# A convolution, a bidirectional LSTM and an LSTM decoder: 128-row padding, one shared wait, a gate in PSUM

## The edit

The last block of the convolution's rows and weights, 64 of 128 rows, is filled up with zeros to 128 rows, in the gathered rows, their transposes, both parts and the weights. In the encoder's second half ScalarE signals the input gates on the semaphore that the forget product counts on, so that the scan has one wait in place of two. In the decoder ScalarE writes the forget gate into PSUM instead of SBUF; the forget product reads it there, and reads the cell state from a copy in SBUF that a new VectorE operation makes in each step, between the 32-bit hidden state and its low part.

```diff
@@ tiles and padding
-        rows = sb("rows", [P, LEAD, GK])
+        rows = sb("rows", [P, LEAD, NK * P])
...
-                    nc.gpsimd.indirect_dma_start(rows[:, q, :], None, table, ...)
+                    nc.gpsimd.indirect_dma_start(rows[:, q, 0:GK], None, table, ...)
...
+            v.memset(convw[GK - (NK - 1) * P:P, NK - 1, :], 0.0).then_inc(s_pad, 1)
+            v.memset(rows[:, :, GK:], 0.0).then_inc(s_pad, 1)
...
-            for m, k in ((slice(0, NK - 1), P), (slice(NK - 1, NK), D)):
-                v.tensor_scalar(cw_hi[0:k, m, :], convw[0:k, m, :], SW, None, ALU.mult).then_inc(s_cw, 1)
+            dve.wait_ge(s_pad, 2)
+            v.tensor_scalar(cw_hi[:], convw[:], SW, None, ALU.mult).then_inc(s_cw, 1)
...
@@ transposes, splits and products of the last block (the same in the lead and in the loop)
-                        nc.tensor.transpose(pB[0:D, 0:P], rows[:, q, (NK - 1) * P:GK], ident[:]).then_inc(e_t4, SEED)
+                        nc.tensor.transpose(pB[:, 0:P], rows[:, q, (NK - 1) * P:], ident[:]).then_inc(e_t4, SEED)
...
-                        nc.scalar.activation(rT_hi[0:D, q, 4 * P:5 * P], pB[0:D, 0:P], ACT.Copy, scale=SX).then_inc(e_hi4, SEED)
+                        nc.scalar.activation(rT_hi[:, q, 4 * P:5 * P], pB[:, 0:P], ACT.Copy, scale=SX).then_inc(e_hi4, SEED)
...
-                        low_rows(q, slice(4 * P, 5 * P), pB[0:D, 0:P], D, e_r4, SEED)
+                        low_rows(q, slice(4 * P, 5 * P), pB[:, 0:P], P, e_r4, SEED)
...
-                        rows_k = D if m == NK - 1 else P
-                        last = mm(pB[:, 2 * P:2 * P + D], (rT_hi[:, 1 - q, :], rT_hi[:, 1 - q, :], rT_lo[:, 1 - q, :])[k][0:rows_k, m * P:(m + 1) * P],
-                                  (cw_hi, cw_lo, cw_hi)[k][0:rows_k, m, :], start=(m, k) == (0, 0))
+                        last = mm(pB[:, 2 * P:2 * P + D], (rT_hi[:, 1 - q, :], rT_hi[:, 1 - q, :], rT_lo[:, 1 - q, :])[k][:, m * P:(m + 1) * P],
+                                  (cw_hi, cw_lo, cw_hi)[k][:, m, :], start=(m, k) == (0, 0))
@@ the encoder's second half: ScalarE's signal counts on the semaphore of the forget product
-                    act_step(0, s, zi[0], zf[0], af[0], ai[0], ao[0], n)
-                    act_step(1, s, zi[1], zf[1], af[1], ai[1], None, n)
+                    act_step(0, s, late, zi[0], zf[0], af[0], dp[0], ao[0], n)
+                    act_step(1, s, late, zi[1], zf[1], af[1], dp[1], None, n)
...
-                        cell(d, late, dp[d], ai[d], dc[d], n)
+                        cell(d, late, dp[d], None, dc[d], n, T // 2)
...
-                    dve.wait_ge(dp_, n * 2)
+                    dve.wait_ge(dp_, n * 2 - before)
@@ the decoder: forget gate in PSUM (bank z_f_b), the cell state read from a copy in SBUF
-            return (x[:, 0:2 * B].rearrange("p (b k) -> p b k", k=2), x[:, 2 * B:3 * B], x[:, 3 * B:4 * B])
+            return (x[:, 0:2 * B].rearrange("p (b k) -> p b k", k=2), x[:, 2 * B:3 * B], x[:, 3 * B:4 * B], x[:, 4 * B:5 * B])
-        own = [(cs[d][:], tc[d][:], h32[d][:]) for d in range(2)]
-        late = [cell_bank(pA), cell_bank(pB)]
+        own = [(cs[d][:], tc[d][:], h32[d][:], gf[d][:]) for d in range(2)]
+        late = [cell_bank(x)[0:3] + (gf[d][:],) for d, x in enumerate((pA, pB))]
...
-            a.activation(gf[d][:], z_f[d][:, k * B:(k + 1) * B], ACT.Sigmoid, scale=1 / S).then_inc(af_, 1)
+            a.activation(home[d][3], z_f[d][:, k * B:(k + 1) * B], ACT.Sigmoid, scale=1 / S).then_inc(af_, 1)
...
-                v.tensor_tensor(gfc[d][:, :, 1], gf[d][:], c_[:, :, 1], ALU.mult).then_inc(dp_, 1)
+                v.tensor_tensor(gfc[d][:, :, 1], home[d][3], (late if home is late else own)[d][0][:, :, 1], ALU.mult).then_inc(dp_, 1)
...
+            def keep(d, home):
+
+                v.tensor_copy(cs[d][:, :, 1], home[d][0][:, :, 1])
...
-            v.memset(decode[0][0], 0.0).then_inc(s_prep, 1)
+            v.memset(cs[0][:], 0.0).then_inc(s_prep, 1)
...
                         hidden(0, s, decode, dat, ddhi, ddh, n)
+                        keep(0, decode)
                         low(0, s, decode, ddh, ddlo, n)
```

More of the change, by code:

```diff
@@ L177, in tower @@
         s_cw = sem("s_cw")
+        s_pad = sem("s_pad")
         e_t4 = sem("e_t4")
@@ L302, in gather @@
                 chunk = k // 2 if k % 2 == 0 else NCH - 1 - k // 2
-                nc.gpsimd.indirect_dma_start(rows[:, lead_row[k], :], None, table,
+                nc.gpsimd.indirect_dma_start(rows[:, lead_row[k], 0:GK], None, table,
                                              bass.IndirectOffsetOnAxis(ap=idx[:, chunk:chunk + 1], axis=0)).then_inc(s_rows[lead_row[k]], 16)
@@ L339, in embed @@
                     pool.wait_ge(e_tr, SEED * (j + 7))
-                    nc.gpsimd.indirect_dma_start(rows[:, q, :], None, table, bass.IndirectOffsetOnAxis(ap=idx_c[:, q:q + 1], axis=0)).then_inc(s_rows[q], 16)
+                    nc.gpsimd.indirect_dma_start(rows[:, q, 0:GK], None, table, bass.IndirectOffsetOnAxis(ap=idx_c[:, q:q + 1], axis=0)).then_inc(s_rows[q], 16)
             def consts(k):
@@ L382, in place, with act_step @@
             return s % SEED if d == 0 else SEED - 1 - s % SEED
-        def act_step(d, s, zi_, zf_, af_, ai_, ao_, n):
+        def act_step(d, s, home, zi_, zf_, af_, ai_, ao_, n):
             a = nc.scalar
@@ L404, in act_cell @@
         def act_cell(d, home, at_, dc_, n):
-            c_, t_, _ = home[d]
+            c_, t_ = home[d][0:2]
             nc.scalar.wait_ge(dc_, n)
@@ L452, in gates @@
                 s, d = divmod(k, 2)
-                act_step(d, s % STEPS, zi[d], zf[d], af[d], ai[d], ao[d], i + s + 1)
+                act_step(d, s % STEPS, own, zi[d], zf[d], af[d], ai[d], ao[d], i + s + 1)
             def pair(i, t, n, x, prep=False, last=False):
@@ L486, in lead @@
                     act.wait_ge(e_conv, SEED * (j + 5))
-                nc.scalar.activation(rT_hi[0:D, q, 4 * P:5 * P], lead_t4[q][0:D, 0:P], ACT.Copy, scale=SX).then_inc(e_hi4, SEED)
+                nc.scalar.activation(rT_hi[:, q, 4 * P:5 * P], lead_t4[q][:, 0:P], ACT.Copy, scale=SX).then_inc(e_hi4, SEED)
                 act.wait_ge(e_tr, SEED * (j + 7))
@@ L536, in chunk @@
                     if steps:
-                        act_step(0, s, dzi, dzf, daf, dready, dao, i * STEPS + s + 1)
+                        act_step(0, s, decode, dzi, dzf, daf, dready, dao, i * STEPS + s + 1)
                     if first and s == 7:
@@ L700, in products @@
                 for m, k in PRODUCTS:
-                    rows_k = D if m == NK - 1 else P
-                    last = mm(dst, (rT_hi[:, q, :], rT_hi[:, q, :], rT_lo[:, q, :])[k][0:rows_k, m * P:(m + 1) * P],
-                              (cw_hi, cw_lo, cw_hi)[k][0:rows_k, m, :], start=(m, k) == (0, 0))
+                    last = mm(dst, (rT_hi[:, q, :], rT_hi[:, q, :], rT_lo[:, q, :])[k][:, m * P:(m + 1) * P],
+                              (cw_hi, cw_lo, cw_hi)[k][:, m, :], start=(m, k) == (0, 0))
                 last.then_inc(last_, SEED)
@@ L712, in lead @@
                     pe.wait_ge(e_split, SEED * (j + 5))
-                nc.tensor.transpose(lead_t4[q][0:D, 0:P], rows[:, buf, (NK - 1) * P:GK], ident[:]).then_inc(e_t4, SEED)
+                nc.tensor.transpose(lead_t4[q][:, 0:P], rows[:, buf, (NK - 1) * P:], ident[:]).then_inc(e_t4, SEED)
                 for m in range(NK - 1):
@@ L728, in _ @@
             pe.wait_ge(s_const, 2)
+            pe.wait_ge(s_pad, 2)
             for j in range(-LEAD, 0):
@@ L736, in _ @@
                     row.then_inc(s_row, 1)
-                    pe.wait_ge(s_cw, 4)
+                    pe.wait_ge(s_cw, 2)
                 if j == -3:
@@ L877, in _ @@
             dve.wait_ge(s_conv, 48)
-            for m, k in ((slice(0, NK - 1), P), (slice(NK - 1, NK), D)):
-                v.tensor_scalar(cw_hi[0:k, m, :], convw[0:k, m, :], SW, None, ALU.mult).then_inc(s_cw, 1)
[L880 to L883, removed]
+            dve.wait_ge(s_pad, 2)
+            v.tensor_scalar(cw_hi[:], convw[:], SW, None, ALU.mult).then_inc(s_cw, 1)
+            dve.wait_ge(s_cw, 1)
+            v.scalar_tensor_tensor(out=cw_lo[:], in0=convw[:], scalar=SW, in1=cw_hi[:], op0=ALU.mult, op1=ALU.subtract).then_inc(s_cw, 1)
             dve.wait_ge(s_small, 16)
@@ L959, in lead @@
                 dve.wait_ge(e_hi4, SEED * (j + 7))
-                low_rows(q, slice(4 * P, 5 * P), lead_t4[q][0:D, 0:P], D, e_r4, SEED)
+                low_rows(q, slice(4 * P, 5 * P), lead_t4[q][:, 0:P], P, e_r4, SEED)
                 if j >= -4:
@@ L988, in forget, with cell @@
             def forget(d, home, af_, dp_, n):
-                c_ = home[d][0]
                 dve.wait_ge(af_, n)
-                v.tensor_tensor(gfc[d][:, :, 1], gf[d][:], c_[:, :, 1], ALU.mult).then_inc(dp_, 1)
-            def cell(d, home, dp_, ai_, dc_, n):
```

(6 more changed lines are left out.)

## The computation

```python
def reference(x, emb, W, b, ...):                     # x: 16 x 512 token ids
    idx = clip(x[..., None] + arange(-4, 5), 0, 50256)   # 9 neighbouring ids
    h = einsum('btkh,ohk->bto', emb[idx], W) + b         # 9 x 64 = 576 inputs, 64 outputs
    n = layernorm(h)
    h_fwd = lstm(n @ Wf + bf, Uf)                        # last state, 128 wide
    h_bwd = lstm(n @ Wb + bb, Ub, reverse=True)
    rep = broadcast(concat([h_fwd, h_bwd]))              # the same at every step
    h = h + lstm(rep @ Wd + bd, Ud, return_sequences=True) @ Wo + bo
    # lstm step: i, f, g, o = split(x_t + h @ U)
    #   c = sigmoid(f) * c + sigmoid(i) * tanh(g);  h = sigmoid(o) * tanh(c)
    n = layernorm(h)
    return h + top2_mixture_of_6_experts(n)              # router 64-32-6, experts 64-64-64-64
```

## Baseline

| what | value |
|---|---|
| median time (3 runs) | 1808.14 us (1807.84 to 1809.61) |
| the profiled execution | 1808.19 us, span 1806.3 us |
| granted TensorE clock after the first 30 us | 0.50 of full speed: 1.2 GHz |
| 30 to 480 us (encoder, first half) | PE 439.87, DVE 417.30, ACT 343.75 busy of 450 us |
| 480 to 860 us (encoder, second half, up to about 935) | PE 296.78, DVE 310.31, ACT 254.53 busy of 380 us |
| 860 to 1806 us (decoder for the most part) | PE 796.83, DVE 700.72, ACT 481.31 busy of 946 us |
| chain of waits, 299 to 308.5 us | PE pB (products) 17.9%, z_igo_f 16.9%, z_igo_b 12.6%, pA (transposes) 9.9% |
| high part of the forward state in that stretch | written from 300.85 for 0.17 us |

### Profiler output for the unedited kernel

One profiled execution on the slowest core, in us unless ns is written; L12 is line 12 of the kernel. 1 busy time (PEld: TensorE's weight loads), 2 busy tenths in 40 slices (PEclk: granted clock), 3 DMA queues, 4 the chain that ended last, 5 costly groups with the idle time before them and its releaser, 6 DMA issues.

```text
span 1806.3 us, 78360 instructions
## 1 busy us (share of the span) xinstructions
PE 1549.5 (86%) x25216; PEld 1291.5 (72%) x25216; DVE 1444.7 (80%) x10012; ACT 1093.4 (61%) x8720; POOL 257.4 (14%) x337
## 2 busy tenths in 40 slices
PE   6999999999877777777767888888888888888887
PEld 5888888888666666666656777777777777777776
DVE  6999999999788888888876777777777777777776
ACT  5777777777666666666654455455554545545453
POOL 4222222222000000000001111111111111111111
PEclk7555555555555555555555555555555555555555
DMA  4111111111000000000000000000000000000000
GB/s 120 39 39 39 39 39 39 40 42 37 3 1 0 0 0 0 0 0 0 0 1 3 2 2 3 2 3 2 2 3 2 2 3 2 3 2 2 3 2 4
DMA packets 17737, 23.81 MB, mean 13 GB/s; under 512 B 12709, under 2 KB 12710, under 8 KB 17702
## 3 DMA queue, kind: packets, MB, share of 16 engines
q0 software_dynamic: 5120, 18.88, 3.7%
q1 hardware_dynamic: 12582, 4.50, 1.0%
HBM read 21.27 MB, written 2.10 MB: 13 GB/s over the span
## 4 chain that ended last, share of the span: by engine, by line
issue 30%; PE 29%; DVE 26%; POOL 8%; ACT 6%; DVEq 0%; DMA 0%; POOLq 0%; ACTq 0%
PE z_igo_f L570 11%; POOL ex L375 6%; PE z_f_f L570 5%; PE z_igo_b L570 5%; DVE gfcf L991 4%; ACT gff L391 4%; PE pB L570 4%; DVE pB L1000 3%; DVE pA L1000 3%; DVE hhif L1006 3%; PE pA L642 2%; POOL rstd L373 2%; DVE gfcb L991 2%; DVE csf L1000 1%; DVE csb L1000 1%
## 5 line engine op out<-in xcount | busy, mean ns | idle before, releaser
L570 PEld LDWEIGHTS z_igo_f<-hhif,hi 128*128 128x128 f16 x3072 | 222.4, 105 | 319.3 <-DVE hhif L1006 313.6
L570 PE MATMUL z_igo_f<-hhif,hi 128*128 128x16 f16 x3072 | 310.8, 182 | 140.4 <-DVE hhif L1006 129.6
L391 ACT ACTIVATE gff<-z_f_f 128x16 f32<-128x16 f32 x1024 | 187.5, 183 | 370.6 <-PE z_f_f L570 367.8
L570 PE MATMUL z_igo_f<-hhif,lo 128*128 128x16 f16 x3072 | 287.8, 174 | 0.0
L570 PE MATMUL z_igo_f<-hlof,hi 128*128 128x16 f16 x3072 | 233.0, 174 | 0.0
L570 PEld LDWEIGHTS z_igo_f<-hhif,lo 128*128 128x128 f16 x3072 | 230.8, 109 | 0.0
L991 DVE TENSOR_TENSOR gfcf<-gff,z_f_b 128x16 f32<-128x16 f32 x512 | 87.9, 172 | 153.7 <-ACT gff L391 147.2
L570 PE MATMUL z_f_f<-hlof,hi 128*128 128x16 f16 x1024 | 195.0, 190 | 0.0
L402 ACT ACTIVATE gof<-z_igo_f 128x16 f32<-128x16 f32 x1024 | 194.6, 190 | 0.0
L393 ACT ACTIVATE gif<-z_igo_f 128x16 f32<-128x16 f32 x1024 | 189.8, 185 | 0.0
L394 ACT ACTIVATE gfcf<-z_igo_f 128x16 f32<-128x16 f32 x1024 | 184.4, 180 | 0.0
(11 more groups left out here) (253 smaller groups left out, 6393.2 us busy)
## 6 DMA issues: line engine op xcount, KB each, us to landing
out_h<-yout SPq DMA_DIRECT2D x64, 32.0 KB
rows<-in_table,idx_c POOLq DMA_INDIRECT x58, 3.6
raw<-in_L_attn_Wd SPq DMA_DIRECT2D x2, 256.0 KB, 3.4
raw<-in_L_attn_Uf SPq DMA_DIRECT2D x1, 256.0 KB
raw<-in_L_attn_Ub SPq DMA_DIRECT2D x1, 256.0 KB
raw<-in_L_attn_Wf SPq DMA_DIRECT2D x2, 128.0 KB
raw<-in_L_attn_Wb SPq DMA_DIRECT2D x2, 128.0 KB
raw<-in_L_attn_Ud SPq DMA_DIRECT2D x1, 256.0 KB, 2.6
```

What stands on the lines that cost most here:

```text
L391: a.activation(gf[d][:], z_f[d][:, k * B:(k + 1) * B], ACT.Sigmoid, scale=1 / S).then_inc(af_, 1)
L570: return nc.tensor.matmul(o, l, r, start=start, stop=True, skip_group_check=True)
```

## A guess before measuring

Three recurrences in a row, each a latency loop between TensorE, ScalarE and VectorE, so nanoseconds per step count. Gains of 10 (padding), 4.4 (shared wait) and 5 (decoder) sum to 19 us, giving 1789 us, range 1779 to 1800.

## Timing with the edit

New time over old: 0.9898, so faster.

The changed kernel takes 1790.05 us (median of 4 runs, 1789.2 to 1790.2) against 1808.06 us (4 runs, 1807.84 to 1809.61) on the same chip: ratio 0.9898, 95% interval 0.9884 to 0.9913, so 18.0 us less. The forecast was 1789 us, faster.

The account below looks back on a forecast made before the run.

Parts of the forecast that it names:

- forecast 10 us: Encoder's first half: padding removes both gaps at the 64-row operands, 0.17 us counted in each of some 60 chunks, 10 us.
- TensorE alone kept the recurrence waiting there: Encoder's first half: the hidden state, begun at 300.85, lay ready before the forward recurrence began at 301.52.
- 0.17 of 0.23 us per chunk: Encoder's first half: 0.23 us excess at the row changes, at most 14 us in all; 0.17 counted per chunk.
- the backward chain would be ready 0.05 us too late for more: Encoder's first half: backward chain ready about 0.05 us after it could then start; VectorE binds other stretches; so 0.17 each.
- forecast 4.4 us: Encoder's second half: one wait instead of two cuts idle before the scan from 51 to 34 ns, 17 ns x 256 steps.
- the ring of the second half: Encoder's second half: the loop of latencies that sets each step; the backward scan is on it, 17 ns a step.
- forecast 5 us: Decoder: forget gate written to PSUM, 168 instead of 183 ns, 15 ns x 512 is 7.7 us, cut to 5.
- The first term: Decoder: the added copy fits into the 0.21 us ahead of the low part, operations issuing 0.09 us apart; no cost counted.
- the forecast's way to a slower kernel of 1840 us: Decoder: copy does not fit, pushes low part and TensorE's next matmul back 0.09 us in 512 steps; slower given 0.05.
- The second term: Decoder: steps where TensorE's feed-forward work leaves no slack give nothing back, so 5 us instead of 7.7.

## Looking back

### Why the prediction was right

The kernel became 18.0 us faster, by three separate gains, and the main cause is the padding: alone it measured 10.3 us (ratio 0.9943, 0.9927 to 0.9960). The shared wait alone measured 4.6 us, the decoder's part alone 4.4 us; together they make 19.3 against 18.0 in one kernel, which is within the scatter of three separate ratios (their intervals reach 1.6 to 3 us to each side).

**The padding: forecast 10 us, measured 10.5 in the encoder's first half.** The prediction read a pause of about 0.12 us on TensorE at each of two places per chunk, where the operands of consecutive matmuls go from 128 to 64 rows and back, and held that TensorE alone kept the recurrence waiting there. The mechanism holds. In the kernel before, each of 49 chunks has 0.174 us between the starts at the one change and 0.171 at the other, where 0.053 is usual; in the changed kernel the products and the recurrence behind them start 0.05 to 0.06 us apart. With only the products at 128 rows and everything else of the last block at 64 the kernel took 1797.1 us, so neither the transposes nor the splits are the cause. With the three 64-row products spread over two places, four changes of rows per chunk instead of two and the same 15 matmuls, it took 1821.9 us, 0.227 us more per chunk. So one change costs 0.11 us. The Trainium skill's page TensorEngine Tiling (Array Packing), Key Properties, says that changing the tiling mode, and not just the tile, drains the engine. These traces agree for a change of the operands' rows, with 0.12 us at each; at a change of the output's partitions alone, 128 to 64, they show no pause, and there the measurement decides.

**Not all of the pause came back, as forecast: 0.17 of 0.23 us per chunk.** The period of a chunk fell by 0.174 us. In the forecast the backward chain would be ready 0.05 us too late for more, and the size came out so, but the loss sits in another place than TensorE. The forward matmuls behind the products now start 0.25 us after the hidden state is written instead of 0.47 (means of 56 chunks), so nearly all of the pause did come back on TensorE. Further on in the same step, on VectorE, part of it is lost again. ScalarE's forward forget gate, then VectorE's product that waits for it, before:

```profile
301.97 0.18 ACT L391 ACTIVATE gff<-z_f_f 128x16 f32<-128x16 f32 x1 [0.16 <-PE z_f_f L570]
302.19 0.18 DVE L991 TENSOR_TENSOR gfcf<-gff,csf 128x16 f32<-128x16 f32 x1
```

and after:

```profile
303.24 0.18 ACT L392 ACTIVATE gff<-z_f_f 128x16 f32<-128x16 f32 x1
303.43 0.17 DVE L1007 SCALAR_TENSOR_TENSOR h32b<-gob,tcb 128x16 f32<-128x16 f32 x1
303.51 0.17 DVE L990 TENSOR_TENSOR gfcf<-gff,csf 128x16 f32<-128x16 f32 x1
```

The product started 0.04 us after the gate's end and now starts 0.09 after it (means: 0.033 and 0.088), because in program order it stands behind the two writes of the backward hidden state, at 303.34 and 303.43. So it is the backward chain that keeps back the rest, through VectorE's order. This is read from the traces; no run moved those writes.

**The shared wait: forecast 4.4 us, measured 4.2 in the encoder's second half and 4.6 alone.** The forecast held that a scan with one wait has 34 ns of idle time before it and one with two has 51, and that the backward scan is on the ring of the second half. With nothing but that wait changed both scans have 34 ns, and the mean step is 1.683 instead of 1.700 us. That the mean step fell by just the forecast's 17 ns is partly luck: seven of eight steps lost 17 to 26 ns, and the one across the end of the program's loop took 12 ns more. What lengthens that step is open.

**The decoder: forecast 5 us, measured 4.1 in the decoder and 4.4 alone.** The mechanism holds, and two terms were not what the forecast took them for. ScalarE's forget gate fell from 183 to 168 ns, and the forget product starts 201 ns after the gate's start instead of 217. The Trainium skill's page ScalarE: Activation LUTs, Step-by-step: what each stage is for, has a write of ScalarE into PSUM as the one with the lower latency; the trace agrees, 168 against 183 ns for the same shape. The first term: the forecast let the copy, and the forget product that reads it, be free. The copy does fill the idle time ahead of the low part, which went from 17.6 us to none without delaying TensorE, so the forecast's way to a slower kernel of 1840 us did not happen. But in the changed kernel the forget product takes 175 ns instead of 172, and 3 of the gate's 15 to 16 ns go there; a free step gained 11 to 14 ns and not 15. With the copy and the read from it, and the gate still in SBUF, the kernel took 1810.76 us against 1809.23 for the kernel before, and the free steps 4 to 8 ns more; 5 of them lie between the forget product's start and the scan's (206 to 211 ns). Why that product takes longer is open. Two inputs in SBUF are not reason enough, as the same product with both in SBUF takes 170 to 172 ns in the encoder's first half. The second term: the forecast took a third of the gain off, without a row for the third, for steps in which TensorE's feed-forward work leaves no slack. Three of eight steps gave nothing: 1.677, 1.692 and 1.702 us before, 1.678, 1.693 and 1.701 after. That is near the third that was taken off, which was luck. Two of them do wait for TensorE's feed-forward work, but GpSimd sets when that chain can start, and the third waits for GpSimd directly. The timeline of the changed kernel, in the step that follows scan 2 (a chunk's eight scans are counted from 0):

```profile
1299.73 0.55 POOL L374 TENSOR_TENSOR rstd<-ve,halfneg 128x1 f32<-128x1 f32 x1 [4.11 <-DVE ve L1179]
...
1300.16 0.23 DVE L999 TENSOR_TENSOR_SCAN z_f_b<-gif,gfcf 128x32 f32<-128x32 f32 x1
1300.32 0.32 DVE L1131 TENSOR_SCALAR fx<-y,mv,rstd 128x64 f32<-128x64 f32 x1
...
1300.62 0.17 DVE L1005 SCALAR_TENSOR_TENSOR hhif<-gof,z_f_b 128x16 f16<-128x16 f32 x1
...
1300.68 0.48 PE L803 MATMUL pA<-ident,fx 128*128 128x128 f32 x1 [0.89 <-DVE fx L1131]
...
1300.95 0.22 PE L571 MATMUL z_igo_f<-hhif,hi 128*128 128x16 f16 x1
```

GpSimd's power ends at 1300.28, the product that needs it starts at 1300.32, its transpose at 1300.68, and the recurrence behind the transpose at 1300.95, though its operand was written by 1300.79. In the changed kernel this product starts 36 ns after GpSimd's end and 159 ns after the scan (means from chunk 3 on), while VectorE's next operation behind a scan that nothing holds starts after 142 ns. Before the change it was 147 ns: GpSimd held this step by 5 ns and now holds it by 17, which takes the gain away. In the step that follows scan 3 the four products behind that transpose stand ahead of the recurrence on TensorE. The step that follows scan 7, in the same kernel:

```profile
1307.22 1.65 POOL L376 TENSOR_TENSOR ex<-ebase,dl 128x8 f32<-128x8 f32 x1 [6.94 <-DVE dl L1136]
...
1308.70 0.17 ACT L408 ACTIVATE z_f_b<-z_f_b 128x16 f32<-128x16 f32 x1
...
1308.90 0.16 DVE L1139 TENSOR_REDUCE exs<-ex 128x1 f32<-128x8 f32 x1
1308.98 0.16 DVE L1005 SCALAR_TENSOR_TENSOR hhif<-gof,z_f_b 128x16 f16<-128x16 f32 x1
```

GpSimd's exponential, 1.65 us long, ends at 1308.87; VectorE's sum of it stands ahead of the hidden state in program order and starts at 1308.90, so the hidden state starts at 1308.98, though its tanh had ended at 1308.87. These readings are of the trace; no run took either GpSimd operation away. So the forecast had the held steps in the right number, and for two of the three it had the engine on which they wait, but not the one that takes the gain away.

The first scan's start, 0.7 us later after the change, lies between 28.0 and 29.0 us over the kernels run here, and at 28.9 in the one that adds only the decoder's copy, so nothing is made of it.

### What to carry to other kernels

A pause between two matmuls with nothing to wait for, where the operands' row count changes, is worth padding away if TensorE holds the next step there: here the 64 more rows cost the products no time, as they start 0.05 us apart either way, and a change of rows cost 0.11 us. If padding is not possible, keep the odd blocks together, since each separate place costs two changes. In a latency ring judge each step of a chunk by itself: five of eight steps took the gain in full, and the other three, held by another engine's chain, took none. Look for the place where a gain is lost again: the padding gave back 0.22 us on TensorE, and 0.05 of it went to VectorE's program order.

### What the runs showed of the hardware

- A change of a matmul's operand rows between 128 and 64 held TensorE for 0.12 us in either direction (0.174 and 0.171 us between starts instead of 0.053) at a granted clock of 0.5 (1.2 GHz); a transpose with 64 output partitions between matmuls with 128 held it for nothing.
- A second wait in front of a VectorE scan cost 17 ns in the mean and about 20 in a plain step, although both signals were there in time: ScalarE's gate ran from 702.07 for 0.18 us, the forget product from 702.13 for 0.17, and the scan began at 702.35, 0.10 us after the gate's end. With the shared wait it begins 0.08 after it, and elsewhere VectorE starts 0.03 us after the end of a gate that it waits for.
- A VectorE copy of 128x16 of 167 ns, put between a write and the operation that waits for that write, left that operation where it was (0.21 us after the write's start, with the copy and without). In the decoder the forget product took 176 ns with both inputs in SBUF, 172 with the cell state in PSUM and 175 with the gate in PSUM; in the encoder's first half it took 170 to 172 ns with both in SBUF.
